# A masked attention fill with a wait per mask, and a 9-wide head attention with score sums on TensorE

## The diff under test

1. First attention (`n == 0`): each maxima product waits for the mask it reads alone; the first group's masks are made in the order in which they are used. In the fill the maxima use banks 4, 5, 2 and 3 by turns in place of 4 and 5, and the first query product has a bank of its own. Layer 1's modulation vectors and gates move from units 4 and 5 to units 32, 34 and 36.
2. `heads`: for tiles 0 to 6 the products are laid out with d outermost, and TensorE adds them up by nine products with the identity, accumulated in bank 4; VectorE takes maximum and difference from there. Tile 7 keeps the reduction on VectorE. The stages are spread over one iteration more, layer 2's vectors and gates come in the last three iterations, and the third step of the exponential is issued between the fifth and the sixth of the nine sums.

```diff
+HEAD_ORDER = [0, 2, 1, 3]
...
-    return list(range(PER_TILE * (j - 3), PER_TILE * (j - 2))) if j >= 3 else []
+    return list(range(PER_TILE * (j - 3), PER_TILE * (j - 2))) if 3 <= j <= T else []
...
+SCORES_ON_PE = T - 1
...
-        prod = [ws[:, k * H * H * D:(k + 1) * H * H * D] for k in range(3)]
+        prod = [ws[:, 0:H * H * D], Gf[:, T * C:T * C + H * H * D], ws[:, H * H * D:2 * H * H * D]]
...
+        def mask_ready(eng, n, i, c):
+
+            unit = n // 2 * 8 + i
+            if n == 0:
+                eng.wait_ge(km_act, masks_on_act(n, unit) + HEAD_ORDER.index(c) + 1)
+            elif c < MASKS_ON_ACT[n]:
+                eng.wait_ge(km_act, masks_on_act(n, unit) + c + 1)
+            else:
+                eng.wait_ge(km_pool, masks_on_pool(n, unit) + c - MASKS_ON_ACT[n] + 1)
...
             def ada_vectors(n, part):
 
+                k = 4 if n == 1 else 6
                 if part == 0:
                     pe.wait_ge(ada_in[n], 48)
-                    claim(("ada", n), 6)
-                o = psum[:, 6, :]
+                    claim(("ada", n), k)
+                o = psum[:, k, :]
                 for kind in (2 * part, 2 * part + 1):
...
-                    k = 6 - (4, 4, 2)[n] * b
+                    k = ((6, 2), (5, 4), (6, 7))[n][b]
...
             def mx_mm(n, i, qt, j):
 
-                for c in ((0, 2, 1, 3)[j],):
-                    if n == 0 and qt == 0 and c == GR - 1:
-                        pe.wait_ge(km_act, masks_on_act(n, i + 1))
-                    k = 4 + j % 2
+                for c in (HEAD_ORDER[j],):
+                    if qt == 0:
+                        mask_ready(pe, n, i, c)
+                    k = (4, 5, 2, 3)[j] if 4 * i + qt < SCORES_AFTER else 4 + j % 2
                     o = claim(("mx", n, i, qt, c), k)
                     pe.matmul(o, q1[:, i % 2, qt * 128:(qt + 1) * 128], km[:, i % 3, c, :],
...
-                o = claim(("qk", n, i, part), 7)
+                k = 7 if i or part else 5
+                o = claim(("qk", n, i, part), k)
...
+            def head_scores(j, between):
+
+                pe.wait_ge(hprod_done, j + 1)
+                o = claim(("hs", j), 4)
+                for d in range(D):
+                    last = pe.matmul(o[:, 0:H * H], ident[:], prod[j % 2][:, d * H * H:(d + 1) * H * H], start=(d == 0), stop=(d == D - 1))
+                    if d == D - 1:
+                        last.then_inc(filled[4], 1)
+                    if d == D // 2:
+                        for k in between:
+                            exponential(k)
...
                         evacuated(pe, ("qk", n, g, 0))
-                        pe.wait_ge(km_act, masks_on_act(n, n // 2 * 8 + g + 1) - (n == 0))
-                        if n == 2:
-                            pe.wait_ge(km_pool, masks_on_pool(n, n // 2 * 8 + g + 1))
...
-                    if n == 0 and u == 4:
-                        for half in range(2):
-                            ada_vectors(1, half)
-                    if n == 0 and u == 5:
+                    if n == 0 and u in (UNITS, UNITS + 2):
+                        ada_vectors(1, (u - UNITS) // 2)
+                    if n == 0 and u == UNITS + 4:
                         gate_vectors(1)
...
-                    norm_bound(0)
-                    for half in range(2):
-                        ada_vectors(2, half)
-                    gate_vectors(2)
-                    norm_bound(1)
-                    for j in range(T + 1):
-                        for k in expm_steps(j):
+                    for j in range(T + 2):
+                        steps = expm_steps(j)
+                        for k in steps[0:2]:
                             exponential(k)
-                        if 1 <= j < T - 3:
-                            head_values(j + 3)
+                        if j < SCORES_ON_PE:
+                            head_scores(j, steps[2:3])
+                        else:
+                            for k in steps[2:3]:
+                                exponential(k)
+                        if j < 2:
+                            norm_bound(j)
+                        if SCORES_ON_PE <= j < SCORES_ON_PE + 2:
+                            ada_vectors(2, j - SCORES_ON_PE)
+                        if j == T + 1:
+                            gate_vectors(2)
+                        for k in steps[3:]:
+                            exponential(k)
+                        if 2 <= j < T - 2:
+                            head_values(j + 2)
...
                 def products(j):
 
                     dve.wait_ge(head_turned, j + 1)
-                    if j >= 2:
-                        dve.wait_ge(hsum_done, j - 1)
-                    if j == 1:
-                        dve.wait_ge(skraw_in, 64)
-                    q, k = (a.rearrange("p (h d) -> p h d", h=H) for a in (psum[:, j % 4, 0:C], hk[:, j, :]))
-                    then(dve.tensor_tensor(prod[j % 2].rearrange("p (h k d) -> p h k d", h=H, k=H),
-                                           q.unsqueeze(2).broadcast_to([128, H, H, D]),
-                                           k.unsqueeze(1).broadcast_to([128, H, H, D]), ALU.mult))
-
-                for j in range(T + 1):
+                    q, k = psum[:, j % 4, 0:C], hk[:, j, :]
+                    if j < SCORES_ON_PE:
+                        dve.tensor_tensor(prod[j % 2].rearrange("p (d h k) -> p d h k", d=D, h=H),
+                                          q.rearrange("p (h d) -> p d h", h=H).unsqueeze(3).broadcast_to([128, D, H, H]),
+                                          k.rearrange("p (d k) -> p d k", d=D).unsqueeze(2).broadcast_to([128, D, H, H]),
+                                          ALU.mult).then_inc(hprod_done, 1)
+                    else:
+                        q, k = (a.rearrange("p (h d) -> p h d", h=H) for a in (q, k))
+                        then(dve.tensor_tensor(prod[j % 2].rearrange("p (h k d) -> p h k d", h=H, k=H),
+                                               q.unsqueeze(2).broadcast_to([128, H, H, D]),
+                                               k.unsqueeze(1).broadcast_to([128, H, H, D]), ALU.mult))
+
+                def less_maximum(j):
+
+                    S = hS[:, j % 4]
+                    if j < SCORES_ON_PE:
+                        o = full(dve, ("hs", j))[:, 0:H * H].rearrange("p (h k) -> p h k", h=H)
+                    else:
+                        o = S
+                        then(dve.tensor_reduce(S, prod[j % 2].rearrange("p (h k d) -> p h k d", h=H, k=H), AX.X, ALU.add))
+                    then(dve.tensor_reduce(hmax[:, j % 2], o, AX.X, ALU.max))
+                    dve.tensor_tensor(S, o, hmax[:, j % 2].unsqueeze(2).broadcast_to([128, H, H]),
+                                      ALU.subtract).then_inc(empty(("hs", j)) if j < SCORES_ON_PE else hs_done, 1)
+
+                for j in range(T + 2):
                     if j == 3:
                         exponential_start()
                     if j < T:
-                        S = hS[:, j % 4]
                         products(j)
+                    if j == 1:
+                        generators()
+                    if j == T + 1:
+                        ada_vectors(2)
                     if j == 2:
                         norm_bound()
-                        ada_vectors(2)
                     exponentials(j, 0)
-                    if j < T:
-                        if j >= 4:
-                            dve.wait_ge(ho_done, j - 3)
-                        dve.tensor_reduce(S, prod[j % 2].rearrange("p (h k d) -> p h k d", h=H, k=H), AX.X, ALU.add).then_inc(hsum_done, 1)
-                    if j == 1:
-                        generators()
+                    if 1 <= j < T + 1:
+                        less_maximum(j - 1)
                     exponentials(j, 1)
-                    if j < T:
-                        dve.wait_ge(hsum_done, j + 1)
-                        then(dve.tensor_reduce(hmax[:, j % 2], S, AX.X, ALU.max))
-                        dve.tensor_tensor(S, S, hmax[:, j % 2].unsqueeze(2).broadcast_to([128, H, H]), ALU.subtract).then_inc(hs_done, 1)
-                    t1 = j - 1
-                    S1 = hS[:, t1 % 4]
-                    if j >= 1:
-                        dve.wait_ge(hp_done, t1 + 1)
-                        dve.tensor_reduce(hden[:, t1], S1, AX.X, ALU.add)
-                    if j >= 1:
+                    t2 = j - 2
+                    if j >= 2:
+                        S2 = hS[:, t2 % 4]
+                        dve.wait_ge(hp_done, t2 + 1)
+                        dve.tensor_reduce(hden[:, t2], S2, AX.X, ALU.add)
                         pv = prod[2].rearrange("p (h d k) -> p h d k", h=H, d=D)
-                        vv = psum[:, t1 % 4, C:2 * C].rearrange("p (d k) -> p d k", d=D)
-                        if t1:
-                            dve.wait_ge(ho_done, t1)
-
```

(73 more changed lines are left out.)

## What the kernel has to compute

```python
# first block (the fourth has the same attention)
ada = silu(c) @ W_ada + b_ada            # shift, scale, gate, twice
h = modulate(layernorm(x), shift_msa, scale_msa)
scores = einsum('blhd,bmhd->bhlm', q * 9 ** -0.5, k)
x = x + gate_msa * (softmax(scores) @ v @ W_proj + b_proj)
# second block: the same vectors from its own weights, attention between the heads of one token
attn = softmax(einsum('nthd,ntkd->nthk', q * 9 ** -0.5, k))      # 16 x 16 a token
out = einsum('nthk,ntkd->nthd', attn, v)
# third block
R = expm(A)                              # A from c, 64 x 64, skew
```

## The kernel as it stood

| | before |
|---|---|
| time, median of 3 (range) | 684.98 us (680.67 to 685.1) |
| profiled execution: time, span | 682.41 us, 680.3 us |
| mean granted TensorE clock | 0.873 |
| busy: TensorE, VectorE, ScalarE, GpSimd | 535.5, 451.1, 302.9, 294.1 us |
| chain that ended last | PE 63%, DVE 24%, ACT 6% |

### One profiled run, no edit

The page is one execution under the profiler, slowest core; times in us unless marked ns, Lnnn a source line. Parts: engine busy times, 40 slices in busy tenths (PEclk is TensorE's granted clock), DMA queues, the critical chain, the costliest instruction groups (busy, mean ns, idle before and its releaser), DMA issues.

```text
span 680.3 us, 8304 instructions
## 1 busy us (share of the span) xinstructions
PE 535.5 (79%) x2697; PEld 329.1 (48%) x2697; DVE 451.1 (66%) x937; ACT 302.9 (45%) x432; POOL 294.1 (43%) x660
## 2 busy tenths in 40 slices
PE   4789899999878956542235986579999998999997
PEld 4457354454343724221134475254555554467676
DVE  6473888888345489999988265578888895232212
ACT  2431777777645360101243411326777776631321
POOL 4687868888767878887600200211112200101000
PEclk9886999999988995655557995689999999999999
DMA  8100040000040010000034000000000000000000
GB/s 233 32 8 23 6 128 6 5 5 5 5 157 4 3 48 2 2 2 1 0 87 193 1 1 0 0 1 0 1 1 0 1 1 1 1 0 1 18 0 18
DMA packets 16857, 17.06 MB, mean 25 GB/s; under 512 B 12000, under 2 KB 14800, under 8 KB 16336
## 3 DMA queue, kind: packets, MB, share of 16 engines
q10 hardware_dynamic: 3552, 9.76, 4.7%
q1 hardware_dynamic: 13264, 6.78, 3.8%
HBM read 14.84 MB, written 0.59 MB: 23 GB/s over the span
## 4 chain that ended last, share of the span: by engine, by line
PE 63%; DVE 24%; ACT 6%; issue 5%; DMA 1%; ACTq 1%; DVEq 0%
PE psum L570 10%; PE psum L558 9%; PE psum L612 9%; PE psum L594 8%; PE psum L542 7%; PE psum L363 6%; PE psum L625 5%; DVE nmx L1118 4%; DVE ws L1167 3%; DVE ws L1203 2%; DVE oT L1184 2%; DVE tmp L1209 2%; ACT ws L1462 2%; PE psum L483 2%; PE psum L490 1%
## 5 line engine op out<-in xcount | busy, mean ns | idle before, releaser
L1118 DVE TENSOR_REDUCE nmx<-psum 128x1 f32<-128x512 f32 x256 | 174.0, 689 | 44.9 <-PE psum L570 42.5
L1462 ACT ACTIVATE ws<-psum 128x1024 f32<-128x1024 f32 x128 | 130.2, 1024 | 56.6 <-PE psum L542 54.9
L570 PE MATMUL psum<-km,q 128*128 128x512 f32 x256 | 115.1, 459 | 14.9 <-DVE nmx L1118 9.3
L570 PEld LDWEIGHTS psum<-km,q 128*128 128x128 f32 x256 | 49.9, 197 | 84.3 <-DVE nmx L1118 57.9
L542 PE MATMUL psum<-q,km 128*128 128x512 f32 x256 | 81.8, 403 | 6.2 <-DVE xe L1082 4.4
L558 PE MATMUL psum<-ws 128*32 128x512 f32 x512 | 68.2, 604 | 7.9 <-ACT ws L1462 5.5
L363 PE MATMUL psum<-tB,WB 96*128 96x512 f32 (+1 forms) x92 | 71.1, 773 | 0.0
L1577 ACT ACTIVATE G<-psum 128x512 f32<-128x512 f32 (+1 forms) x60 | 35.8, 596 | 68.8 <-PE psum L363 68.6
L594 PE MATMUL psum<-tA,WA 128*128 128x512 f32 (+1 forms) x120 | 63.6, 611 | 3.0 <-ACT G L1577 1.5
L1633 POOL TENSOR_TENSOR inv<-prow,power 64x3 f32<-64x3 f32 x63 | 55.3, 877 | 23.9 <-DMA prow<-gv 19.4
L1608 POOL TENSOR_SCALAR km<-k_tmp,neg_lo 128x512 fp32r<-128x512 f32 x16 | 25.1, 1568 | 91.6 <-DVE k_tmp L1098 90.8
(11 more groups left out here) (234 smaller groups left out, 910.2 us busy)
## 6 DMA issues: line engine op xcount, KB each, us to landing
ws<-in_skew_w ACTq DMA_DIRECT2D x1, 2048.0 KB, 8.1
WA<-in_wa SPq DMA_DIRECT2D x1, 1818.0 KB, 12.8
G<-in_ada ACTq DMA_DIRECT2D x3, 592.0 KB, 5.7
W<-in_w SPq DMA_DIRECT2D x1, 1440.0 KB, 15.9
ws<-in_wb SPq DMA_DIRECT2D x1, 1363.5 KB, 9.1
WA<-in_wa ACTq DMA_DIRECT2D x1, 952.0 KB, 7.7
W<-in_w ACTq DMA_DIRECT2D x2, 360.0 KB, 10.1
W<-in_wb ACTq DMA_DIRECT2D x1, 714.0 KB, 5.8
```

The lines of the kernel that those rows point to most:

```text
L570: pe.matmul(o, q1[:, i % 2, qt * 128:(qt + 1) * 128], km[:, i % 3, c, :], start=True, stop=True).then_inc(filled[k], 1)
L1118: dve.tensor_reduce(nmx[:, g % 2, part * 4 + c:part * 4 + c + 1], o, AX.X, ALU.max, negate=True).then_inc(empty(job), 1)
L1462: act.activation(Pb[:, buf], psum[:, 2 * pr:2 * pr + 2, :], ACT.Exp, scale=float(D) ** -0.5).then_inc(empty(job), 1)
```

## Timing with the edit

The kernel now needs 4.0% less time.

The kernel after takes 654.1 us, median of four runs (651.78 to 659.73), against 682.83 us for the kernel before in the same runs: a ratio of 0.9595, 95% interval 0.9514 to 0.9677. That is 28.7 us less. The profiled execution of after has a span of 650.0 us; it is the shortest of its four.

A forecast was written before the change was run, and what follows sets the result against it. The prediction took VectorE to bound the heads (95.76 us of work in 99 us). It summed 12 us from the heads and 9 us from the first attention to 21 us gained: 664 us, range 655 to 677 us.

The forecast's parts named there:

- The first attention: First attention: fill gains (10.7, 3 and about 1 us) less 6 us of cost in the drain, about 9 us gained.
- the wait per mask: First attention's fill: first product no longer waits for most of the four masks (2.56 us together); part of 3 us.
- the start: First attention's fill: first product freed from most masks, and masks from the query split; 3 us gained.
- the next layer's vectors and gates: First attention's fill: layer 1's vectors (7.67 us at half clock) and gates (3.03 us) leave; 10.7 us gained.
- four PSUM banks in place of two: First attention's fill: two more banks bring about 1 us.
- the clock: Heads: denser TensorE work raises its clock, from a mean of 0.56, for most of the stretch.
- The moved vectors and gates in the drain: First attention's drain: moved work comes back, partly hidden where TensorE works only 12.86 of 18 us; 6 us of cost.
- The heads: Heads, 246 to 345 us: sum over d goes from VectorE to TensorE for seven tiles; 12 us gained.
- the 17.8 counted: Heads: sum over d, 2.54 us a tile, leaves VectorE for seven tiles; 17.8 us in all.
- the 4 us estimated: Heads: nine 256-column products a tile on TensorE take 4 us at the full clock, 8 at half.
- the fourth exponential step: Heads: at half clock this step of a tile waits behind the sums; a tile takes 12 us or more.
- The strongest way to the other side: Heads stay at half clock, losing 10 us; drain takes back fill's gain: 693 us; slower by over 1% given 0.05.

## Review

### Why the prediction had the direction right and the gain a quarter too small

The forecast was 664 us (655 to 677), 21 us of gain from 684.98; measured were 654.1 us, just under the range, and 28.7 us of gain from 682.83 (by the measured ratio, 684.98 us become 657.2). In the profiled executions the span fell by 30.3 us: about 19.5 in the first attention (the first block), 8.5 in the heads (the second block) and 2.2 after them. The main cause is the first attention, where TensorE stood behind work and waits that VectorE's maxima did not need: with the heads alone put back as before, the kernel took 662.8 us, which leaves some 21 us to the first attention.

- **The first attention, forecast 9 us, measured 19.5.** This term was mis-sized, by two pieces.
  - The prediction counted the wait per mask once, as a part of 3 us at the start, and missed that the old wait stood in front of every group of four heads, ahead of a score product that reads no new mask. That is 0.9 us for each of most of the groups; the stretch of the maxima became 6.9 us shorter. With the wait per group and the old order of the first masks put back, the later groups went back to their old lengths (16.4 us for 15.5), 5.6 us in that stretch, the first attention ended 7.3 us later, and the kernel took 659.3 us.
  - The fill (what comes before the first exponential) shortened by 19.0 us where 14.7 had been counted: 10.7 for the next layer's vectors and gates, which left the fill, 3 for the start, 1 for four PSUM banks in place of two. The start was sized about rightly: from the first key product to the first maximum 8.0 us before, 4.5 after, and 6.0 with the wait per group put back. Two banks in place of four cost 1.7 us at an equal clock. Vectors and gates put back cost 8.6 us in the fill. What is left goes with the clock, for which the forecast had no term here: before, the fill ran at 1.2 GHz from 31 to 37 us, with the vectors and after them; after, it ran at 2.4 GHz throughout. A part of that is luck of the profiled execution: another one with the same instructions up to the heads ran at a mean of 0.75 from 31 to 37 us and had its first exponential at 54.2 us, only 14.3 us earlier than before.
- **The moved vectors and gates in the drain (the last units, without maxima), forecast a cost of 6 us, measured 6.4.** Right: with them back in the fill the drain took 18.9 us in place of 25.4, the fill 12.0 us more (3.4 of them a slow clock and a later start of that execution), and the kernel 657.5 us. The move alone is worth about 3 us.
- **The heads, forecast 12 us, measured 8.5.** Right in mechanism, too large by 3.5 us. VectorE's work fell by 16.5 us (99.55 to 83.07), near the 17.8 counted, but 7.9 us came back as idle time, where the prediction allowed 5.8. The step that it lacked is at the start: the first two tiles, with little else for VectorE to do, wait 3.5 us for their sums, which take some 4.1 us a tile at the full clock, near the 4 us estimated. With only five of the nine products of a tile added up this wait is gone, VectorE idles 5.4 us in place of 10.5, and the heads take 88.2 us. A further part goes with the clock. It rose from a mean of 0.55 to 0.76, so that it was full for about half of the stretch, where most of it was forecast. The forecast had the fourth exponential step wait behind the sums at half clock only, and so it was: in the profiled execution the first five sums of these tiles took 4.0 to 4.6 us, partly at 0.50, and VectorE idled 0.8 to 1.4 us before the step's result in three tiles, 3.0 us in all; in another execution of the same heads, at a mean of 0.83, the five sums took 2.4 us in three of four tiles, these waits were 1.3 us, and the heads took 91.3 us.
- **The strongest way to the other side, 693 us** (by its own terms, 10 us above 684.98, it is 695), did not come: it needed the heads at half clock throughout and a drain that takes back the whole gain of the fill.

What stays open: the 2.2 us after the heads, as that stretch took 325 to 331 us in the executions with the change, against 329.8 before; and how much of the clock in the fill the change brought and how much the execution. Putting back the wait, the vectors and the banks one at a time cost 5.2, 3.4 and 3.6 us, together 12.2, with intervals that overlap that of after, while the first attention's part as a whole brought about 21 us in the times (684.06 to 662.75 us). In the traces these three are worth 7.3, 3 and 1.7 us, and a bank of its own for the first query product 2.0 (8.0 to 6.0 us above): some 14 of the 19.5 us. The other 5.5 us fit the slower clock in the fill of before, but no run put back two together.

### What to carry to other kernels

Look at what stands in program order behind a wait, not only at what needs it: an in-order engine that waits for three masks holds up products that read none of them, and a small "idle before" of a busy engine's line (6.2 us before the score products in the page of before) repeats at every group. Do not trust the name beside such an idle time if that instruction ended earlier than the idle time did; find the one that ended last. Work moved off the bound engine is worth its time less the new waits: if the steps of a second dependent chain stand behind the moved work, they wait when it runs slow (here where five sums took 4 us in place of 2.4). To put them ahead of it would be the remedy, which no run here tried.

### What the runs showed of the hardware

The same program met different clocks in the fill. After and the run that leaves out four of the nine sums have the same instructions up to the heads; their first exponentials came at 49.5 and 54.2 us, with a granted clock of 1.00 and 0.75 between 31 and 37 us. The four runs of after line up by their mean clock: spans of 650.0, 651.0, 653.7 and 657.9 us at 0.924, 0.921, 0.916 and 0.909. A single profile can thus give to an edit what belongs to the clock, as with two PSUM banks in place of four, where the first exponential came 5.5 us later and 1.7 us of it were the banks'. The Trainium skill, "TensorE: Matmul & The Clock Gate", section "What's actually happening", says that the number of slow products at a kernel's start varies from run to run; these traces agree in that two executions of the same code stood at different clocks between 31 and 37 us, and were 4.7 us apart at the first exponential.

TensorE's busy share alone did not tell its clock. The vectors' two-column products kept TensorE busy for all of 7.67 us at 0.50 before, where the clock had already fallen when the first of them began (0.50 from 50.4 us, they from 51.68); in the drain of after each half of them ran at 1.00, coming out of dense products, and took 2.17 us.
